# Rotating the keys on VectorE and moving value products and key stacks behind the first stacked query

## What was changed

The keys are rotated by VectorE, which multiplies them out of PSUM by sine and cosine; GpSimd only adds the two results, and ScalarE's copy of the keys is gone. The values of context tiles 0 and 1 are now made where the keys of these tiles were, and the keys where the values were. The values of context tiles 2 and 3 and key stacks 5 to 7 stand in START, behind the first stacked query; START's 14 "HOT" products are gone, and its last three "TA" steps stand in units 2, 5 and 8. The first key stack stands behind the second products of chunk 1 and no longer behind `hidden(4)`. VectorE's subtraction for chunk 2 of `w1` stands behind the four rotations, and the zeroing of `qst` is halved and shared with GpSimd. The load of the value weights is issued ahead of that of the key weights. The diff, cut:

```diff
-FILL_MID = {13: [("TW", 0, 0), ("TW", 0, 1)], 14: [("TW", 0, 2), ("TW", 0, 3)], 15: [("OA", 0, 0), ("LM", 0, 0), ("LN", 3, 0), ("T", 1, 1)]}
-FILL = {11: [("TS", 0, 0)], 12: [("T", 0, 0)], 13: [("OP", 0, 0), ("OP", 0, 1), ("T", 1, 0)], 14: [("OP", 0, 2), ("OP", 0, 3)], 15: [("OP", 1, 0)]}
+FILL_MID = {0: [("AZ", 0, 0)], 13: [("TW", 0, 0), ("TW", 0, 1)], 14: [("TW", 0, 2), ("TW", 0, 3)], 15: [("OA", 0, 0), ("LM", 0, 0), ("LN", 3, 0), ("T", 1, 1)]}
+FILL = {2: [("TA", 0, 1)], 5: [("TA", 0, 2)], 8: [("TA", 0, 3)], 11: [("TS", 0, 0)], 12: [("T", 0, 0)], 13: [("OP", 0, 0), ("OP", 0, 1), ("T", 1, 0)], 14: [("OP", 0, 2), ("OP", 0, 3)], 15: [("OP", 1, 0)]}
...
-START = [("LV", 2, 1), ("S", 0, 0), ("HOT", 0, 4), ("M", 0, 0), ("S", 1, 0), ("M", 0, 1), ("LN", 2, 1), ("M", 0, 2), ("TA", 0, 0), ("HOT", 0, 4),
-         ("M", 0, 3), ("HOT", 0, 2), ("M", 1, 0), ("X3T", 1, 0), ("AZ", 0, 0), ("M", 1, 1), ("S", 2, 0), ("QP", 1, 0), ("RO", 0, -1), ("X3R", 1, 0)]
-START += [("M", 1, 2), ("QP", 1, 1), ("M", 1, 3), ("S", 3, 0), ("TA", 0, 1), ("M", 2, 0), ("QP", 1, 2), ("M", 2, 1), ("TA", 0, 2), ("RO", 1, -1),
-          ("M", 2, 2), ("S", 4, 0), ("M", 2, 3), ("HOT", 1, 4), ("TA", 0, 3)]
+START = [("VP", 2, 0), ("LV", 2, 1), ("S", 0, 0), ("VP", 2, 1), ("VP", 3, 0), ("M", 0, 0), ("S", 1, 0), ("M", 0, 1), ("LN", 2, 1), ("VP", 3, 1), ("M", 0, 2),
+         ("TA", 0, 0), ("KT", 5, 0), ("M", 0, 3), ("X3T", 1, 0), ("M", 1, 0), ("KT", 6, 0), ("M", 1, 1), ("S", 2, 0), ("QP", 1, 0), ("RO", 0, -1), ("X3R", 1, 0)]
+START += [("M", 1, 2), ("QP", 1, 1), ("M", 1, 3), ("S", 3, 0), ("M", 2, 0), ("QP", 1, 2), ("M", 2, 1), ("KT", 7, 0), ("RO", 1, -1),
+          ("M", 2, 2), ("S", 4, 0), ("M", 2, 3)]
...
-            sp.dma_start(wkv[:, :, 0:D], t["wkv"][:, :, 0:D]).then_inc(ld["wk"], 16)
+            sp.dma_start(wkv[:, 1], t["wkv"][:, :, D:2 * D]).then_inc(ld["wv"], 16)
             sp.dma_start(x[:], t["x"]).then_inc(ld["x"], 16)
-            sp.dma_start(wkv[:, :, D:2 * D], t["wkv"][:, :, D:2 * D]).then_inc(ld["wv"], 16)
+            sp.dma_start(wkv[:, 0], t["wkv"][:, :, 0:D]).then_inc(ld["wk"], 16)
...
-            keys_values("VP", 1, 0)
+            keys_values("KP", 0, 0)
             transpose_tokens("X2T", 1, 0)
-            keys_values("VP", 1, 1)
+            keys_values("KP", 0, 1)
             transpose_tokens("X2T", 1, 1)
             keys_values("KP", 0, 2)
...
             keys_values("KP", 0, 3)
             hidden_first(w1l[0], x2h, 2)
-            keys_values("VP", 1, 2)
-            keys_values("VP", 1, 3)
             hidden(2)
             hidden(3)
             second(0, 0)
             second(0, 1).then_inc(f2_chunk, 1)
             hidden(4)
             pe.wait_ge(ident_round, 1)
+            hidden(5)
+            second(1, 0)
+            second(1, 1).then_inc(f2_chunk, 1)
             key_stack(0)
-            hidden(5)
+            hidden(6)
             key_stack(1)
-            second(1, 0)
+            hidden(7)
             key_stack(2)
-            second(1, 1).then_inc(f2_chunk, 1)
+            second(2, 0)
             key_stack(3)
-            hidden(6)
+            second(3, 0).then_inc(filled("F2", 0), 1)
             key_stack(4)
-            hidden(7)
-            key_stack(5)
-
-            second(2, 0)
-            key_stack(6)
-            second(3, 0).then_inc(filled("F2", 0), 1)
-            key_stack(7)
             second(2, 1).then_inc(f2_chunk, 1)
+            second(3, 1, (0,))
             transpose_tokens("X3T", 2, 0)
+            second(3, 1, (1,))
...
                 elif kind == "HOT":
-                    if i == 0:
-                        wait_read(pe, "KT", 0)
-                        wait_read(pe, "QP", 0)
-                    elif i == 1:
-                        wait_read(pe, "X3T", 1)
-                    b = PLAN[(("QP", 0), ("X3T", 1), ("T", (1, 1)))[i]][0]
+                    b = PLAN["T", (1, 1)][0]
                     for _ in range(k):
                         pe.matmul(bank[b], kst[:, 0, 0:P], kst[:, 0, :], start=True, stop=True)
+                elif kind == "KT":
+                    key_stack(i)
+                elif kind == "VP":
+                    keys_values("VP", 1, i, (k,))
...
-            second(3, 1, (0,))
             pe.wait_ge(w1_his, CHUNK_Q)
             pe.wait_ge(w1_los, CHUNK_Q)
             for part in range(3):
                 queries(0, part)
-            second(3, 1, (1, 2, 3)).then_inc(filled("F2", 1), 1)
-            pe.wait_ge(qst_zero, 1)
-            event("S", 0, 0)
-            for kind, u, n in (e for e in ATTENTION if e != ("S", 0, 0)):
+            second(3, 1, (2, 3)).then_inc(filled("F2", 1), 1)
+            pe.wait_ge(qst_zero, 2)
+            for kind, u, n in ATTENTION:
...
-            def key_copy(i):
-                act.activation(kr[:, i, :], group(act, "KP", i), ACT.Copy).then_inc(emptied("KP", i), 1)
...
             w1_round(2)
+            w2_round(0)
             gelu_pair(0)
-            key_copy(2)
             gelu_pair(1)
-            w2_round(0)
-            value_copy(2)
-            key_copy(3)
-            value_copy(3)
+            gelu(1)
             act.wait_ge(z_done, T)
             act.activation(tz[:], zr[:], ACT.Tanh, scale=0.5, bias=half_rb[:, 0:1]).then_inc(z_tanh, 1)
-            gelu(1)
             w2_round(1)
             w1_round(3)
             act.wait_ge(const_set, 1)
+            w2_round(2)
+            gelu_pair(4)
+            gelu_pair(5)
             key_round(0)
             key_round(1)
-            gelu_pair(4)
+            w2_round(3)
+            w1_round(CHUNK_Q)
             key_stack(0)
             key_round(2)
-            w2_round(2)
-            gelu_pair(5)
+            gelu_pair(6)
             key_stack(1)
             key_round(3)
+            gelu_pair(7)
             key_stack(2)
             key_round(4)
-            w2_round(3)
             key_stack(3)
             key_round(5)
-            w1_round(CHUNK_Q)
-            gelu_pair(6)
+            act.wait_ge(x_b2, T)
             key_stack(4)
             key_round(6)
-            gelu_pair(7)
-            key_stack(5)
             key_round(7)
-            key_stack(6)
-            act.wait_ge(x_b2, T)
-            key_stack(7)
             act.activation(warm[:, 3:4], minus_half, ACT.Exp)
...
+            def rotate_keys(i):
+                src = group(dve, "KP", i)
+                dve.wait_ge(tables, 2)
+                if i >= 2:
+                    dve.wait_ge(k_rope, i - 1)
+                z2 = src.rearrange("p (h f e) -> p h f e", h=H, e=2)
+                r2 = rbuf[:, i % 2, :].rearrange("p (h f e) -> p h f e", h=H, e=2)
+                for e in range(2):
+                    dve.tensor_tensor(r2[:, :, :, e], z2[:, :, :, 1 - e], sind[:, i, :, e].unsqueeze(1).to_broadcast([P, H, 2 * HALF]), ALU.mult)
+                dve.tensor_tensor(kr[:, i, :].rearrange("p (h f) -> p h f", h=H), src.rearrange("p (h f) -> p h f", h=H),
+                                  cosd[:, i].rearrange("p f e -> p (f e)").unsqueeze(1).to_broadcast([P, H, HD]), ALU.mult).then_inc(emptied("KP", i), 1)
+
             for k in range(KF):
                 w1_first_rest(k)
             dve.tensor_copy(ident_r[:], ident).then_inc(ident_round, 1)
             w1_rest(1)
-            w1_rest(2)
+
+            def split_pair(p):
+                c = p // 2
+                wait_read(dve, "F1", p)
+                f = slice(2 * p % FPC, 2 * p % FPC + 2)
+                dve.tensor_tensor(gl[:, c % 2, f, :], g[:, c % 2, f, :], f32(gh[:, c % 2, f, :]), ALU.subtract).then_inc(g_lo, 1)
+
+            def split_hidden(c):
+                split_pair(2 * c)
+                split_pair(2 * c + 1)
+
+            w2_rest(0)
+            rotate_keys(0)
+            split_pair(0)
+            rotate_keys(1)
+            split_pair(1)
             dve.wait_ge(ld["rw"], 16)
             for i in range(T):
                 dve.tensor_tensor_reduce(qn[:, i, :], xn[:, i, :], rw[:], 1.0, 0.0, ALU.mult, ALU.add, zr[:, i:i + 1]).then_inc(z_done, 1)
-
-            def split_hidden(c):
-                for p in (2 * c, 2 * c + 1):
-                    wait_read(dve, "F1", p)
-                    f = slice(2 * p % FPC, 2 * p % FPC + 2)
-                    dve.tensor_tensor(gl[:, c % 2, f, :], g[:, c % 2, f, :], f32(gh[:, c % 2, f, :]), ALU.subtract).then_inc(g_lo, 1)
-
-            split_hidden(0)
-            w2_rest(0)
+            rotate_keys(2)
+            rotate_keys(3)
+            w1_rest(2)
             split_hidden(1)
             w2_rest(1)
             w1_rest(3)
...
             split_hidden(2)
 
             group(dve, "F1", 5)
-            dve.memset(f32(qst[:].rearrange("p r a h n -> p (r a h n)")), 0.0).then_inc(qst_zero, 1)
+            dve.memset(f32(qst[64:P, :, :, 0, :]), 0.0).then_inc(qst_zero, 1)
+            w2_rest(3)
+            split_pair(6)
             w1_rest(CHUNK_Q)
-            w2_rest(3)
-            split_hidden(3)
+            split_pair(7)
...
```

(109 more changed lines are left out.)

6 lines of the change are left out of this document (2 added, 4 removed).

## The computation

```python
x = x + single_head_mix(layernorm(x), ctx, Wq, bq, Wk, bk)    # softmax over 512 context rows
x = x + ffn(layernorm(x), router_w, router_b, w1, b1, w2, b2) # 512 -> 2048 -> 512, gelu, sigmoid router weight
x = x + attention(layernorm(x), ctx, pos, Wq, Wkv, Wout, bout)# 32 heads of 16, keys and queries rotated
x = x + x @ ternary(weight).T + bias

q = (x @ Wq).reshape(b, n, 32, 16)
k, v = split(ctx @ Wkv, 2)
q, k = axial_rope(q, pos), axial_rope(k, pos)   # out = z * cos + (pairs of z swapped) * (-sin, sin)
w = softmax(q @ k.T / 4)
out = (w @ v) @ Wout + bout
```

## Where the time went without the edit

| | before |
|---|---|
| time, median of 2 runs | 183.99 us (183.85 to 184.12) |
| the profiled execution's own time | 184.07 us |
| its span on the slowest core (core 7) | 182.3 us |
| spans of all cores | 175.0 to 182.3 us |
| mean granted clock of TensorE, by core | 0.959 (core 7) to 0.984 (core 1) |
| TensorE (PE) busy | 169.0 us, 93% |
| VectorE (DVE) busy | 127.0 us, 70% |
| ScalarE (ACT) busy | 123.6 us, 68% |
| GpSimd (POOL) busy | 92.7 us, 51% |

### One profiled run, no edit

How to read it: one execution, slowest core, us unless ns; L and a number is a source line. 1 busy time by engine, 2 the same in 40 slices (tenths; PEclk the granted TensorE clock), 3 DMA queues, 4 the chain that set the end, 5 groups by cost and what they waited for, 6 DMA issues and landing times.

```text
span 182.3 us, 3862 instructions; the slowest of 8 cores (175.0 to 182.3 us)
## 1 busy us (share of the span) xinstructions
PE 169.0 (93%) x1394; PEld 141.7 (78%) x1394; DVE 127.0 (70%) x241; ACT 123.6 (68%) x254; POOL 92.7 (51%) x168
## 2 busy tenths in 40 slices
PE   7947999899999659999999999899999999999993
PEld 6625868699998659899887777788888888888772
DVE  2698863689666706848442689979989989975572
ACT  3418789473979546899755366989989988867310
POOL 3081395730899951131410687786877831871230
PEclk9997899998899857999999999999999999999999
DMA  5899800596505410033005400000000000000011
GB/s 162 164 393 343 277 7 0 176 259 257 207 27 230 169 63 4 0 92 138 0 4 165 143 37 1 4 2 6 1 5 1 8 2 4 4 4 4 0 53 62
DMA packets 4210, 15.85 MB, mean 87 GB/s; under 512 B 480, under 2 KB 1248, under 8 KB 2784
## 3 DMA queue, kind: packets, MB, share of 16 engines
q1 hardware_dynamic: 4192, 15.62, 26.2%
HBM read 15.02 MB, written 0.52 MB: 85 GB/s over the span
## 4 chain that ended last, share of the span: by engine, by line
PE 84%; DVE 4%; ACT 4%; issue 3%; DMA 3%; SPq 0%; DVEq 0%; ACTq 0%
PE banks L380 35%; PE banks L666 9%; PE banks L632 9%; PE banks L655 9%; PE banks L532 3%; PE banks L520 3%; PE banks L462 3%; DMA ct<-in_ctx 3%; PE banks L613 2%; PE banks L696 2%; DVE ang L941 2%; PE banks L436 2%; ACT w2h L891 1%; PE banks L624 1%; PE banks L644 1%
## 5 line engine op out<-in xcount | busy, mean ns | idle before, releaser
L1117 DVE TENSOR_REDUCE nmx<-banks 128x1 f32<-128x512 f32 x64 | 40.8, 681 | 5.1 <-PE banks L632 5.1
L897 ACT ACTIVATE wt<-banks 128x512 f32<-128x512 f32 x64 | 34.8, 595 | 6.2 <-PE banks L655 5.4
L632 PE MATMUL banks<-kst,qst 128*128 128x512 f32 x64 | 27.7, 438 | 0.0
L655 PE MATMUL banks<-qst,kst 128*128 128x256 f32 x128 | 25.5, 288 | 0.5 <-ACT wt L897 0.5
L655 PEld LDWEIGHTS banks<-qst,kst 128*128 128x128 f32 x128 | 21.5, 188 | 3.7 <-ACT wt L897 1.2
L666 PE MATMUL banks<-wt,va 128*17 128x128 f32 x512 | 17.1, 274 | 0.1
L1180 POOL TENSOR_TENSOR rstd<-veps,small_sb 128x1 f32<-128x1 f32 x8 | 4.7, 628 | 23.6 <-DVE veps L976 23.6
L1220 POOL TENSOR_TENSOR kstg<-kr,kstg 128x256 fp32r<-128x256 f32 x8 | 7.1, 891 | 17.8 <-ACT kstg L824 17.8
L1041 DVE TENSOR_TENSOR w2l<-w2r,w2h 128x2048 fp32r<-128x2048 f32 x4 | 9.6, 2392 | 9.1 <-ACT w2h L766 9.1
L380 PE MATMUL banks<-x2h,w1h 128*128 128x256 f32 x48 | 14.7, 307 | 0.0
L666 PEld LDWEIGHTS banks<-wt,va 128*17 128x17 f32 x512 | 12.6, 97 | 2.5 <-issue 0.5
(11 more groups left out here) (195 smaller groups left out, 449.9 us busy)
## 6 DMA issues: line engine op xcount, KB each, us to landing
w1r<-in_w SPq DMA_DIRECT2D x4, 1024.0 KB, 11.4
w2r<-in_w SPq DMA_DIRECT2D x4, 1024.0 KB, 8.8
wkv<-in_wkv SPq DMA_DIRECT2D x2, 512.0 KB, 8.0
w1r<-in_l_wq SPq DMA_DIRECT2D x1, 1024.0 KB, 6.1
w2r<-in_l_wout SPq DMA_DIRECT2D x1, 1024.0 KB, 5.7
w2r<-in_l_wt SPq DMA_DIRECT2D x1, 1024.0 KB, 5.4
ct<-in_ctx SPq DMA_DIRECT2D x2, 256.0 KB, 4.2
x<-in_x SPq DMA_DIRECT2D x1, 512.0 KB, 7.9
```

The costliest lines, as they stand in the source:

```text
L632: pe.matmul(wait_bank(pe, "M", (u, n)), qst[:, u % RING, n // 2, n % 2, :], kst[:, 2 * q + n // 2, :], start=True, stop=True).then_inc(fil ...
L655: mm = pe.matmul(bank[number % SCORE_BANKS][:, pr * 2 * P:(pr + 1) * 2 * P], kst[:, 2 * q + pr, cols(n)], qst[:, u % RING, pr].rearrange(" ...
L897: act.activation(wt[:, number % WT_RING, :], bank[number % SCORE_BANKS], ACT.Exp, scale=float(HD) ** -0.5).then_inc(exp_done, 1)
L1117: dve.tensor_reduce(nmx[:, u, n:n + 1], group(dve, "M", (u, n)), AX.X, ALU.max, negate=True).then_inc(emptied("M", (u, n)), 1)
```

## On the chip

Faster: a run takes 3.9% less time than it did.

The changed kernel takes 177.22 us (median of 12 runs, 176.56 to 178.60) against 184.46 us for the kernel before beside it (10 runs, nine of them 183.37 to 185.47 and one 195.96). The ratio is 0.961, with a 95% interval from 0.958 to 0.963: 3.9% faster, or 7.2 us. The profiled execution took 177.12 us; its span on the slowest core (now core 3) is 175.3 us, and the cores span 170.0 to 175.3 us.

A forecast was written before the change was run, and what follows sets the result against it. TensorE was taken to bound the kernel nearly everywhere, except in one feed-forward hole. Gains of 3.4 + 2.6 = 6.0 us and 3.0 us make 9.0; less 1.5 and 1.5 given back, net 6.0 us: 178.0 us, range 174.5 to 181.5.

The forecast's parts named there:

- The hole closes because GpSimd is relieved: Feed-forward stage, ahead of the first key stack: taking most of the rotation from GpSimd removes TensorE's idle time, 3.4 us.
- The slow clock, 2.6 us: Behind TensorE's idle time, the clock granted at 0.50 for 5.2 us costs about half of that; 2.6 us gained.
- The unread products, 3.0 us: START: its 14 unread products go, and TensorE puts more of its own work in their place; 3.0 us gained.
- The 3.8 us: START: 14 unread products take about 3.8 us, from four that take 1.09 us; 3.0 us of it was counted.
- Given back, 3.0 us: Losses: 1.5 us waiting at the third weight chunk, 1.5 us for ScalarE's copies in START and attention's sums.
- The 1.5 us allowed ahead of the third weight chunk: VectorE's rotations stand before this chunk's low part and TensorE arrives some 3 us earlier: 1.5 us of waiting.
- the other 1.5 us: START carries ScalarE's copies of values and stacks, attention three sums of absolute values: 1.5 us more.
- the wait and the clock (6.0 forecast): At the first key stack: 3.4 us of idle time and 2.6 us of slow clock go, 6.0 us gained.
- Cores with a smaller hole gain less: Cores where TensorE idles less gain less; given as the reason for not forecasting a lower time, without a size.
- The strongest way to the other side: TensorE waits 4 us at the third chunk, clock 0.50; START's idle time lowers it again: 188 us; slower over 2%: 0.07.

## Review

### Why the prediction was right, and which of its terms were off

Forecast were 178.0 us (174.5 to 181.5); 177.22 us were measured, 7.2 us less than before where 6.0 were forecast. The main cause of the gain is that TensorE's wait of 3.4 us ahead of the first key stack, and the slow clock behind it, are gone: on the slowest core of each profiled execution, the stretch from the fifth hidden pair to START, the first steps of attention, takes 43.6 us before and 35.1 us after, and only 1.9 us of this are the three key stacks that moved on into START. What removed the wait is the rotations' move to VectorE together with the order that puts TensorE's and VectorE's work around it. The order alone does not do it: with the rotations left on GpSimd the kernel took 186.8 us, 9.6 us more than the whole change. With two tiles rotated on VectorE in the old order it took 182.4 us, 2 us less than before; all four tiles in the old order were not tried. The second cause is START, where needed work took the place of 14 unread products: with these put back the kernel took 179.7 us, 2.5 us more.

- **The hole closes because GpSimd is relieved: the outcome right, the cause incomplete.** The prediction blamed GpSimd's queue alone for TensorE's idle 3.4 us. Relieving that queue otherwise, by having it add the residual ahead of the third rotation, gained nothing that can be told (184.1 us): all cores then waited 3.0 us for VectorE at the second products. With two tiles on VectorE they waited 2.5 us there, because VectorE's subtraction for these products stood behind rotations and another weight chunk. GpSimd and VectorE were both late, in part because each slows the other. Four subtractions of 512 columns take VectorE 2.49 us with GpSimd idle and 4.94 us beside its rotations; an addition of 512 columns takes GpSimd 1.30 us with VectorE mostly idle or reading PSUM, and 3.31 us beside VectorE's subtractions at 57 us. The Trainium skill has this in "SBUF — State Buffer", section "Who interferes with whom": a VectorE instruction with two SBUF inputs contends with a GpSimd instruction that reads SBUF, one with at most one SBUF input, outside VectorE's 2-port modes, does not; the trace agrees, with the numbers just given. So a rotation that costs GpSimd 4.4 us where VectorE reads PSUM or is mostly idle (33.6 to 38.0 us on core 7 of the kernel before) and 7.1 us beside VectorE's subtractions (46.2 to 53.2 us) costs VectorE 1.3 us from PSUM and GpSimd one addition.
- **The slow clock, 2.6 us: right, a little large.** With twelve unread products in the hole the kernel before took 2.0 us less (1.1 to 2.9), and the clock behind the hole was granted at 1.00 instead of 0.50, its lower level. One execution of the kernel before says nearly the same: from the first key stack to START its core 7, at a mean of 0.93, took 36.8 us, and its core 1, whose clock did not fall, 34.6 us.
- **The unread products, 3.0 us: right, also as to the reason.** Put back into the changed kernel, the 14 cost 2.5 us (START itself 2.7 us longer). Taken out of the kernel before alone, they gained nothing that can be told (ratio 1.001; START itself 1.0 us shorter): there VectorE was busy for 9.7 of START's 10.5 us. The gain is that needed work now stands in their time. The 3.8 us from which the prediction came down to 3.0 are too large a start: the 1.09 us of four products hold the end of the last, and 14 that start 0.227 us apart make 3.2 us.
- **Given back, 3.0 us: its first half too small, its second too large.** The 1.5 us allowed ahead of the third weight chunk hardly show as a wait, 0.1 us on the slowest core and at most 0.8 us on the others, and yet they are there: from the keys of tile 3 to the fifth hidden pair the slowest core took 16.5 us, and before 17.8 us with 3.15 us of value products that stand elsewhere now, so 1.8 us were given back. VectorE, busy all that time, sets the end: on all eight cores of the changed kernel this stretch took 16.4 or 16.5 us, at mean clocks from 0.83 up. Where the clock was at 1.00 (with the unread products put back) it took 16.5 us too on seven of the eight cores and 15.5 us on one, and TensorE waited 2.0 us on the slowest. Of the other 1.5 us, 0.64 us show behind the first scores; that the three sums of absolute values now among the attention units are this 0.64 us was not tried. START gave back next to nothing for ScalarE's copies: TensorE is busy for 12.7 of its 12.9 us.
- **Why the time came out lower.** Between the slowest cores the gains are 6.5 us for the wait and the clock (6.0 forecast) and 3.6 us in START (3.0 forecast). In both, work that ran at 0.81 or 0.82 before now runs at 1.00, some 0.5 us each by estimate: the fifth hidden pair took 3.4 us and takes 2.9 us, two tiles' value products took 3.15 us and take 2.7 us at 0.227 us a product. The prediction had no term for this. With the wait's 3.4 us and the clock's 2.2 us the first of these makes 6.1 of the 6.5 us, and 0.4 us stay unexplained. Given back are 1.8 and 0.6 us, and another 0.7 us stand ahead of the keys of tile 3, which can't be put down to the change, as cores of one execution differ by 5 us there (36.7 to 41.9 us in the changed kernel). So it is chance that the 3.0 us given back come close to the 3.1 us found.
- **Cores with a smaller hole gain less: right.** From the keys of tile 3 to the end each core took 138.6 to 141.1 us before and 133.2 to 133.5 us after, 5.1 us less on core 1 and 7.7 us less on core 7.
- **The strongest way to the other side** needed a wait of 4 us and a fallen clock at the third chunk. In the changed kernel the wait was 0.8 us at most. The run with the rotations on GpSimd shows that such a chain exists: its wait of 5.4 us stood ahead of the key stack, and the kernel was slower than before.

### What to carry to other kernels

When two engines feed the bottleneck, ask what each costs the other before blaming the one whose name ends the wait. Moving one item of GpSimd's queue only moved the wait (3.0 us elsewhere, ratio 0.996), while moving the products with two SBUF inputs to an engine that reads them from PSUM, with that engine's most urgent subtraction first and TensorE's order to match, removed it. In this START, products that only kept TensorE busy were worth nothing when left out (ratio 1.001) and 2.5 us when needed work took their place. And a wait that doesn't show may still be paid: where TensorE ran at 0.83 it arrived just as VectorE was ready, and the stretch was as long (16.5 us) as at 1.00 with a wait of 2.0 us.

### What was not expected of the hardware

- GpSimd and VectorE slow each other: 2.49 against 4.94 us for four subtractions on VectorE, 1.30 against 3.31 us for one addition on GpSimd. The pair of sine products of a rotation took GpSimd between 1.67 us (VectorE reading PSUM) and 5.59 us (VectorE subtracting in SBUF). Not both pay every time: VectorE's subtraction of 2048 columns beside that addition of 3.31 us took 2.29 us (at 57.12 us in the kernel before), as with GpSimd idle, and the next, beside the residual, 3.37 us.
- The same wait does not bring the same clock on every core. With two tiles rotated on VectorE all cores waited 2.5 us at the same place. Behind it the second products took 5.6 and 5.5 us on cores 0 and 3, at 1.00, and 7.1 or 7.2 us on the other six, so the fall cost these some 1.6 us. Core 0 (first line) and core 2, from the first of these products to the fifth hidden pair, with the busy times of PE, PEld, DVE, ACT and POOL, then the granted clock:

```profile
51.02:56.58 5.56, 5.56 (x24) 4.58 (x25) 5.50 (x4) 3.94 (x6) 2.09 (x1) 1.00 0.29 122
...
57.32:64.47 7.15, 7.15 (x24) 5.75 (x25) 5.50 (x4) 3.95 (x6) 3.32 (x2) 0.76 0.38 142
```

- In the changed kernel the clock was granted at 0.82 from 41.9 to 58.1 us on core 3 though TensorE never stopped; 512-column products started 0.263 us apart there and 0.227 us apart at 1.00. The kernel before has such stretches too (0.82 on core 7 from 41.2 to 48.0 us). In the changed kernel it cost nothing on this core, because VectorE set that stretch's end.
